# Unrolled attention with batches prepared in groups of four, and column tiles for values and softmax sums

## The chip, the core and the metric

The kernel runs on one core of a Trainium2 chip. The engines are TensorE (PE in the rows; its weight loads are PEld), VectorE (DVE), ScalarE (ACT), GpSimd (POOL) and SyncE (SP), which issues DMAs. Each takes its instructions strictly in the order of the program and waits on semaphores. The metric is the device time of one execution in microseconds (us), lower is better. All data are fp32; a matmul of plain fp32 operands shows in the trace as two records (two weight loads, two matmuls), one on `F32R` data or a transpose as one.

## The reference

The input is x, 16 batches of 128 positions and 128 features, and a context of 16 batches of 77 positions and 96 features.

```python
q = x_ln @ Wq.T + bq          # 16 heads of 8 features
k, v = split(ctx @ Wkv.T + bkv)
att = softmax(q @ k.T / sqrt(8))          # over the 77 context positions, per head
x = x + tanh(g_xattn) * ((att @ v) @ Wo.T + bo)
cur = layernorm(x)
for r in range(4):            # the same four experts, another router each round
    logits = cur @ Wg[r] + bg[r]
    w = softmax of the two largest of four logits, 0 for the others
    cur = cur + sum_e w_e * (gelu(cur @ W1[e] + b1[e]) @ W2[e] + b2[e])   # 128 -> 512 -> 128
x = x + tanh(g_ffn) * cur
```

`x_ln` is the layer norm of x.

## The kernel before

**Preparation.** All 16 batches are prepared first. x is normalised on DVE (`moments`, `normalise`) and transposed on PE (L958); queries (L969), keys (L963) and values (L949) are projected for four batches at a time. The values are then spread over the rows of all heads with a 0/1 matrix `pick` (L978), and DVE masks them into `v_blk` (L691). The last item of DVE's preparation is `q_lo` for the first two batches (L663).

**Attention.** One batch at a time, the body `attend` inside a hardware loop over two batches. PE computes scores for four quadrants of four heads each (L993): `q_hi` and `q_lo` are the high and low halves of the fp32 queries, `k_hi` and `k_lo` those of the keys, three products per quadrant, K of 32 rows. DVE takes the maximum over the 77 positions (L715) and subtracts it (L719), once for each half of the quadrants (`shift`). ACT exponentiates each half (L533). PE transposes the probabilities in 10 tiles of 128 rows (L1002), ACT moves them to `probT` (L507), and PE multiplies them with `v_st`, a weight tile of 128 columns, into `OT` (L1015). DVE sums the probabilities into `den` (L726) and inverts the 16 sums per row (L730); ACT widens them to 128 columns (L513), PE transposes them (L1025), ACT moves that to `rT_sb`, and DVE multiplies (`normalise_o`, L736). PE projects the output (L1033) and DVE adds the residual (L741). In steady state the queue of PE is: scores of batch b+1 first half, five value tiles of b-1, scores second half, projection of b-2, the other value tiles, then the transposes of b. POOL stages the keys of b+2 (three instructions), the values of b (L414), and a sixteenth of the expert weights' low halves.

**Experts.** 64 units (16 steps of 512 positions, 4 experts each): `up` 12 matmuls of 512 columns (L1101 to L1103), ACT `gelu` and `high`, DVE `low` (L801), `down` 12 matmuls (L1121 to L1123), DVE `share` (L811) and `add_share` (L822). `share` needs the router weights, which DVE computes from 16 small matmuls (`logits`, `router`, `weights`), PE transposes, ACT moves, and two DMAs spread over all partitions (`cwb`). In this kernel the first router runs behind `up(0)`.

All order is written out by hand in the code; there is no scheduler. PSUM has 8 banks of 512 columns: in attention the scores take banks 0 to 3, transposed probabilities banks 4 and 5, `OT` 6 and the rest 7.

## Time and profile before

| | us |
|---|---|
| median of 3 runs | 546.52 (546.14 to 546.67) |
| the profiled execution | 545.69 |
| its span, first to last instruction | 544.0 |
| first scores matmul (L993) | 39.89 |
| first expert matmul (L1101) | 148.93 |
| DVE's last `share` (L811) starts | 538.25 |
| PE busy, DVE busy, ACT busy, POOL busy | 498.3, 408.1, 370.6, 79.0 |

The span has three stages: preparation up to the first scores, attention up to the first expert matmul (with the second layer norm at its end), and experts. Busy time of a row is that of the records; back-to-back matmuls overlap in them, so the distance of their starts says what one costs in a stream.

### The profile page before, as it was taken

Reading aid. Unit: us, or ns where it says so; the run is one execution under the profiler, and the core shown is the slowest. Engines: PE = TensorE matmul, PEld = TensorE weight load, DVE = VectorE, ACT = ScalarE, POOL = GpSimd, SP = SyncE. Lnnn points to the kernel's source line nnn. Section 1 sums busy time; section 2 is a strip of 40 time slices with the busy share of each in tenths; the row PEclk is TensorE's granted clock in tenths of the full one; section 3 lists DMA queues with packets and bytes.
Section 4 is the critical chain, followed back from the end, with each engine's and each line's share of the span. In section 5 each row is a group of like instructions: output and inputs, shape, how many; then the busy total and the mean of one; then the engine's idle time right before and its main releaser. Section 6 shows DMA issues by size and latency. Waiting matters only on the chain.

```text
span 544.0 us, 8396 instructions
## 1 busy us (share of the span) xinstructions
PE 498.3 (92%) x2529; PEld 401.7 (74%) x2529; DVE 408.1 (75%) x792; ACT 370.6 (68%) x717; POOL 79.0 (15%) x149
## 2 busy tenths in 40 slices
PE   0967989999679999999999999999999999999996
PEld 0845777777568788878878887887888788788884
DVE  3789888988955887786688778768877876876775
ACT  1434566556466788597778859777885977787873
POOL 3375565664400000000000000000000000000000
PEclk9985999999988999999999999999999999999999
DMA  5500000000004040021003001200400120040001
GB/s 133 162 2 0 2 0 0 0 0 0 2 0 157 0 157 1 1 77 80 2 1 155 2 0 69 89 2 0 157 1 1 74 84 0 1 175 2 19 1 39
DMA packets 13063, 22.39 MB, mean 41 GB/s; under 512 B 5200, under 2 KB 9957, under 8 KB 10981
## 3 DMA queue, kind: packets, MB, share of 16 engines
q1 hardware_dynamic: 9648, 21.42, 10.8%
q10 hardware_dynamic: 3381, 0.55, 0.6%
q8 instruction: 17, 0.28, 0.2%
q14 instruction: 17, 0.14, 0.1%
HBM read 20.79 MB, written 1.18 MB: 40 GB/s over the span
## 4 chain that ended last, share of the span: by engine, by line
PE 68%; DVE 13%; ACT 9%; issue 6%; DMA 2%; ACTq 1%; DVEq 0%
PE ps L1121 8%; PE ps L1123 8%; PE ps L1122 8%; PE ps L1103 8%; PE ps L1102 8%; PE ps L1101 8%; PE ps L1015 7%; ACT g_sb L590 4%; DVE h_lo L801 4%; PE ps L993 4%; PE ps L1002 3%; ACT h_hi L597 2%; ACT probT L507 2%; DMA rows_in<-in_L_xattn_bkv_dram 1%; PE ps L949 1%
## 5 line engine op out<-in xcount | busy, mean ns | idle before, releaser
L801 DVE TENSOR_TENSOR h_lo<-g_sb,h_hi 128x512 fp32r<-128x512 f32 x256 | 170.5, 688 | 88.1 <-ACT h_hi L597 88.1
L590 ACT ACTIVATE g_sb<-ps,cols 128x512 f32<-128x512 f32 x256 | 174.7, 689 | 60.4 <-PE ps L1103 60.0
L597 ACT ACTIVATE h_hi<-g_sb 128x512 fp32r<-128x512 f32 x256 | 154.8, 634 | 0.0
L1121 PE MATMUL ps<-h_hi,w_hi 128*128 128x512 f32 x256 | 103.3, 404 | 0.0
L1101 PE MATMUL ps<-x_hi,w_hi 128*128 128x512 f32 x256 | 101.9, 398 | 0.8 <-DVE x_lo L795 0.8
L1103 PE MATMUL ps<-x_hi,w_lo 128*128 128x512 f32 x256 | 102.1, 399 | 0.0
L1123 PE MATMUL ps<-h_hi,w_lo 128*128 128x512 f32 x256 | 102.0, 399 | 0.0
L1102 PE MATMUL ps<-x_lo,w_hi 128*128 128x512 f32 x256 | 101.4, 396 | 0.0
L1122 PE MATMUL ps<-h_lo,w_hi 128*128 128x512 f32 x256 | 101.3, 396 | 0.0
L811 DVE SCALAR_TENSOR_TENSOR contrib<-ps,cols,cwb 128x512 f32<-128x512 f32 x64 | 47.8, 746 | 13.6 <-PE ps L1123 8.4
L1101 PEld LDWEIGHTS ps<-x_hi,w_hi 128*128 128x128 f32 x256 | 48.5, 189 | 12.4 <-issue 1.0
L1102 PEld LDWEIGHTS ps<-x_lo,w_hi 128*128 128x128 f32 x256 | 48.4, 189 | 12.1
L1103 PEld LDWEIGHTS ps<-x_hi,w_lo 128*128 128x128 f32 x256 | 48.5, 189 | 11.8
L1123 PEld LDWEIGHTS ps<-h_hi,w_lo 128*128 128x128 f32 x256 | 48.5, 189 | 11.8
L1122 PEld LDWEIGHTS ps<-h_lo,w_hi 128*128 128x128 f32 x256 | 48.5, 190 | 11.3
L1121 PEld LDWEIGHTS ps<-h_hi,w_hi 128*128 128x128 f32 x256 | 48.4, 189 | 10.6
L507 ACT ACTIVATE probT<-ps 128x512 f32<-128x512 f32 (+1 forms) x48 | 23.6, 525 | 35.2 <-PE ps L1002 34.4
L1015 PE MATMUL ps<-probT,v_st 128*128 128x128 f32 (+1 forms) x320 | 43.6, 285 | 0.3 <-issue 0.2
L822 DVE TENSOR_TENSOR cur<-cur,contrib 128x512 f32<-128x512 f32 x64 | 43.9, 685 | 0.1
L1015 PEld LDWEIGHTS ps<-probT,v_st 128*128 128x128 f32 (+1 forms) x320 | 39.2, 196 | 3.4 <-issue 2.2
L715 DVE TENSOR_REDUCE mx<-ps 128x8 f32<-128x616 f32 x32 | 24.6, 769 | 7.9 <-PE ps L993 7.9
L533 ACT ACTIVATE prob<-shifted 128x616 f32<-128x616 f32 x32 | 21.2, 707 | 12.5 <-DVE shifted L719 12.5
(129 smaller groups left out, 503.3 us busy)
## 6 DMA issues: line engine op xcount, KB each, us to landing
cwb<-cw_rows SPq DMA_DIRECT2D x16, 1024.0 KB, 5.9
x_sb<-in_x_dram SPq DMA_DIRECT2D x4, 256.0 KB, 9.1
w_in<-in_L_ffn_W_dram SPq DMA_DIRECT2D x1, 1024.0 KB, 8.0
out_dram<-xn SPq DMA_DIRECT2D x4, 256.0 KB, 2.3
ctx_sb<-in_ctx_dram ACTq DMA_DIRECT2D x1, 462.0 KB
cw_rows<-cwT SPq DMA_DIRECT2D x8, 16.0 KB, 1.4
wq_in<-in_L_xattn_Wq_dram SPq DMA_DIRECT2D x1, 64.0 KB, 2.7
bv_row<-in_L_xattn_bkv_dram ACTq DMA_DIRECT2D x1, 64.0 KB, 9.7
```

Source lines behind the costliest of these rows:

```text
L590: nc.scalar.activation(g_sb[:, k, :], ps[:, k, :], ACT.Gelu_apprx_tanh, bias=b1_c[:, e * NF + k:e * NF + k + 1]).then_inc(gelu_done, 1)
L597: nc.scalar.activation(h_hi[:, u % 2, k, :], g_sb[:, k, :], ACT.Copy).then_inc(hi_done, 1)
L801: nc.vector.tensor_tensor(h_lo[:, u % 2, k, :], g_sb[:, k, :], h_hi[:, u % 2, k, :].bitcast(F32), ALU.subtract).then_inc(lo_done, 1)
L811: nc.vector.scalar_tensor_tensor(out=contrib[:, u % 2, :], in0=ps[:, YB + u % 2, :], scalar=b2_c[:, e:e + 1], in1=cwb[:, i % NC, e, :], op ...
L822: nc.vector.tensor_tensor(cc, cc, contrib[:, u % 2, :], ALU.add).then_inc(added, 1)
L1015: t = mm(OT, v_st[0:n, s, c * P:(c + 1) * P], probT[0:n, c, :], start=c == 0, stop=c == PT - 1)
L1101: mm(ps[:, k, :], w1_hi[:, w], x_hi[:, c, :], start=True, stop=False)
L1102: mm(ps[:, k, :], w1_hi[:, w], x_lo[:, c, :], start=False, stop=False)
L1103: mm(ps[:, k, :], w1_lo[:, w], x_hi[:, c, :], start=False, stop=True).then_inc(w1_done, 1)
L1121: mm(yb, w2_hi[:, w], hh, start=k == 0, stop=False)
L1122: mm(yb, w2_hi[:, w], hl, start=False, stop=False)
L1123: m = mm(yb, w2_lo[:, w], hh, start=False, stop=k == NF - 1)
```

## The change

- The two-batch loop becomes 16 written-out batches.
- Only the first four batches' queries and keys are prepared ahead. The group of the next four is prepared beside the attention of the current four: of the four steps r = 0 to 3 in a group, r = 0 transposes the context, r = 1 projects keys and transposes x, r = 2 projects queries and the first third of the values, r = 3 the other two thirds. These PE pieces ("jobs") write to banks 4 and 5 in turn with the transposed probabilities, and each waits until the reader of the bank's last content is through.
- Values are projected directly in the rows in which they are used: a quadrant's 308 rows (4 heads of 77) make three tiles of 103, 103 and 102 rows (`KC`, `RP`), so 12 tiles a batch instead of 10. The spreading with `pick` and POOL's copy are gone; DVE masks straight into `v_st` (`stage_v`). The bias of the values goes into the output bias instead.
- `weigh_values` is 12 matmuls with 32 weight columns each, into the 32 PSUM rows of their quadrant, and 12 more with the 0/1 weights `row_head`, which give the softmax sums already in the right rows. DVE takes the reciprocal of a 128x128 tile from PSUM and multiplies; the sums over `prob`, the widening, the transpose and the move of `rT` are gone.
- Layer norms after the first group run on POOL, except their moments; the first router runs in steps 13 to 15 of attention, and the second layer norm of groups 0 to 2 too. The last group's follows inside the experts' first units.
- The broadcast of the values' bias to all partitions by DMA is gone; x's first quarter is loaded first, the context in four parts.

In the code before, a DVE queue of one batch of attention (the second, between preparation and loop):

```order
L715 TENSOR_REDUCE mx<-ps 128x8
L719 TENSOR_TENSOR shifted<-ps,mx 128x616
L663 TENSOR_TENSOR q_lo<-qT,q_hi 128x128
L726 TENSOR_REDUCE den<-prob 128x16
L730 RECIPROCAL rden<-den 128x16
L715 TENSOR_REDUCE mx<-ps 128x8
L719 TENSOR_TENSOR shifted<-ps,mx 128x616
L736 TENSOR_TENSOR oT_sb<-ps,rT_sb 128x128
```

Now step r = 2 of a group on DVE and the start of r = 3:

```order
L704 TENSOR_REDUCE mx<-ps 128x8
L708 TENSOR_TENSOR shifted<-ps,mx 128x616
L725 SCALAR_TENSOR_TENSOR x_sb<-ps,tgates,x_sb 128x128
L681 SCALAR_TENSOR_TENSOR q_lo<-ps,cols,q_hi 128x512
L704 TENSOR_REDUCE mx<-ps 128x8
L708 TENSOR_TENSOR shifted<-ps,mx 128x616
L715 RECIPROCAL rT_sb<-ps 128x128
L719 TENSOR_TENSOR oT_sb<-ps,rT_sb 128x128
L691 TENSOR_TENSOR v_st<-ps,row_head 103x16x16
L704 TENSOR_REDUCE mx<-ps 128x8
L708 TENSOR_TENSOR shifted<-ps,mx 128x616
```

The low half of four batches' queries (L681) now stands ahead of the second `shift`, and the mask of the values (L691) ahead of the next batch's first `shift`.

PE, the second batch of attention before:

```order
L993 MATMUL ps<-k_hi,q_hi 128x308 x2
L993 MATMUL ps<-k_lo,q_hi 128x308 x2
L993 MATMUL ps<-k_hi,q_lo 128x308 x2
L1015 MATMUL ps<-probT,v_st 128x128 x5
L1025 MATMUL ps<-ident,bv_row 128x128
L993 MATMUL ps<-k_hi,q_hi 128x308 x2
L993 MATMUL ps<-k_lo,q_hi 128x308 x2
L993 MATMUL ps<-k_hi,q_lo 128x308 x2
L1015 MATMUL ps<-probT,v_st 128x128 x5
L1002 MATMUL ps<-ident,prob 128x128 x9
```

PE in step r = 2 of a group now, from the end of its first scores half to the second group of transposes:

```order
L1016 MATMUL ps<-k_hi,q_lo 128x308 x2
L1043 MATMUL ps<-probT,v_st 32x128 x12
L1048 MATMUL ps<-probT,row_head 32x128 x12
L1028 MATMUL ps<-ident,prob 103x128 x2
L1028 MATMUL ps<-ident,prob 102x128
L1028 MATMUL ps<-ident,prob 103x128
L989 MATMUL ps<-xnT,wT 128x512
L1016 MATMUL ps<-k_hi,q_hi 128x308 x2
L1016 MATMUL ps<-k_lo,q_hi 128x308 x2
L1016 MATMUL ps<-k_hi,q_lo 128x308 x2
L1028 MATMUL ps<-ident,prob 103x128
```

The first third of the transposes and the query projection now stand between the values and the second half of the scores. The rest of the transposes (8), the output projection of the batch before (L1055) and a values job (L997) follow.

The diff, cut to its core:

```diff
+        def between(b):
+            c, r = b // TC + 1, b % TC
+            first, second = [], []
+            if b == 0:
+                first.append((("V", 0, 0), "dve"))
+                second += [(("V", 0, 1), "dve"), (("V", 0, 2), "dve")]
+            if c < NC:
+                first += [[(("CTX", c), "act")], [(("K", c), "act")], [(("Q", c), "dve")], [(("V", c, 1), "dve")]][r]
+                second += [[], [(("XN", c), "act")], [(("V", c, 0), "dve")], [(("V", c, 2), "dve")]][r]
+            if r == TC - 1 and c >= 2:
+                second.append((("XT", c - 2), "act"))
+            if b == B - 3:
+                second.append((("LG", 0), "router"))
+            if b == B - 1:
+                second.append((("CWT", 0), "cwT"))
+            return first, second
...
+            for b in range(B):
+                c, r = b // TC, b % TC
+                if r == 0 and 2 <= c + 1 < NC:
+                    rstd_of(0, c + 1)
+                    normalise(0, c + 1)
+                if r == 2 and 1 <= c:
+                    rstd_of(1, c - 1)
+                    normalise(1, c - 1)
+                if b + 2 < B:
+                    stage_k(b + 2)
+                add_bias(b)
+                if W_AT <= b < W_AT + 8:
+                    split_w(b - W_AT)
+            rstd_of(1, NC - 1)
+            normalise(1, NC - 1)
...
-            def attend(b, s, first=False, scores=True, queries=True):
-                if queries:
-                    stage_q(b + 2, s)
-                split_w(b)
-                if not first:
-                    move_rT(b - 1)
-                for g in range(NG):
-                    move_pt(b, g)
-                widen_rden(b)
-                if scores:
-                    exponentials(b + 1, 0)
-                    exponentials(b + 1, 1)
...
+            for b in range(B):
+                c, r = b // TC + 1, b % TC
+                exponentials(b, 0)
+                move_pt(b, 0)
+                if c < NC:
+                    if r == 0:
+                        move_ctx(c)
+                    if r == 1:
+                        move_k(c)
+                    if r == 2:
+                        stage_q(c)
+                exponentials(b, 1)
+                move_pt(b, 1)
+                move_pt(b, 2)
+                if c < NC and r == 1:
+                    move_xn(c)
+                if r == TC - 1 and c >= 2:
+                    move_cur(c - 2)
+                if W_AT <= b < W_AT + 8:
+                    split_w(b - W_AT)
+                if b == B - 2:
+                    gate(0)
+            move_cwT(0)
...
-            def denominators(b):
-                dve.wait_ge(exp_done, 2 * b + 2)
-                nc.vector.tensor_reduce(den[:, :], prob[:, :].rearrange("p (h m) -> p h m", m=M), AX.X,
-                                        ALU.add).then_inc(den_done, 1)
-                dve.wait_ge(den_done, b + 1)
-                dve.wait_ge(rw_done, b)
-                nc.vector.reciprocal(rden[:, :], den[:, :]).then_inc(rden_done, 1)
-            def attend(b, s, scores=True, queries=True, values=True, residual=True, sums=True):
-                if scores:
-                    shift(b + 1, 0)
-                if queries:
-                    stage_q(b + 2, s)
-                if sums:
-                    denominators(b)
-                if scores:
-                    shift(b + 1, 1)
-                if residual:
-                    add_residual(b - 2)
-                if values:
-                    normalise_o(b - 1)
...
+            def low_q(c):
+                dve.wait_ge(q_hi_done, c + 1)
+                nc.vector.scalar_tensor_tensor(out=q_lo[:, c % 2, :], in0=bank(("Q", c)), scalar=bq_c[:, 0:1],
+                                               in1=q_hi[:, c % 2, :].bitcast(F32),
+                                               op0=ALU.add, op1=ALU.subtract).then_inc(job_dve, 1)
+            def stage_v(c, k):
+                written(dve, ("V", c, k))
+                if c >= 2:
+                    dve.wait_ge(pv_done, TC * (c - 1))
+                n = rows_of[k]
                 nc.vector.tensor_tensor(
+                    v_st[0:n, c % 2, k, :, :, DH * k:DH * k + PW].rearrange("p b q w -> p (b q) w"),
+                    bank(("V", c, k))[0:n, 0:TC * NQ * PW].rearrange("p (b w) -> p b w", w=PW),
+                    row_head[0:n, k, k:k + 2, :].rearrange("p h d -> p (h d)").unsqueeze(1)
+                    .to_broadcast([n, TC * NQ, PW]), ALU.mult).then_inc(job_dve, 1)
             def normalise_o(b):
+                dve.wait_ge(pv_done, b + 1)
+                nc.vector.reciprocal(rT_sb[:, :], acc(b)[:, L:2 * L]).then_inc(rec_done, 1)
+                dve.wait_ge(rec_done, b + 1)
+                if b >= 2:
+                    dve.wait_ge(wo_done, b - 1)
+                nc.vector.tensor_tensor(oT_sb[:, b % 2, :], acc(b)[:, 0:L], rT_sb[:, :], ALU.mult).then_inc(oT_ready, 1)
...
+            for b in range(B):
+                c, r = b // TC + 1, b % TC
+                shift(b, 0)
+                if b >= 2:
+                    add_residual(b - 2)
+                if b == 0:
+                    written(dve, "BO")
+                    dve.wait_ge(bo_gated, 1)
+                    nc.vector.scalar_tensor_tensor(out=bo_row[:, :], in0=bank("BO")[:, 0:D], scalar=tgates[:, 0:1],
+                                                   in1=bo_in[:, :], op0=ALU.mult, op1=ALU.add).then_inc(job_dve, 1)
+                    dve.wait_ge(fill_done, 1)
+                    dve.wait_ge(c_ready, 5)
+                    stage_v(0, 0)
+                if c < NC and r == 2:
+                    low_q(c)
+                if c < NC and r == 3:
+                    stage_v(c, 1)
+                shift(b, 1)
+                if b >= 1:
+                    normalise_o(b - 1)
+                if b == 0:
+                    stage_v(0, 1)
+                    stage_v(0, 2)
+                if c < NC and r == 2:
+                    stage_v(c, 0)
+                if c < NC and r == 3:
+                    stage_v(c, 2)
+                if r == 3 and 1 <= c < NC - 1:
+                    moments(0, c + 1)
+                if r == 1 and c >= 2:
+                    moments(1, c - 2)
+                if r == 0 and c >= 3:
+                if b == B - 3:
+                    router(0)
+                if b == B - 2:
+                    weights(0)
...
-            def attend(b, s, logits=True, values=True, project=True, probs=True):
-                for q in range(NQ):
-                    if logits and q % 2 == 0:
-                        scores(b + 1, 1 - s, q // 2)
-                    if q == 2 and project:
-                        project_o(b - 2)
-                    if values:
-                        weigh_values(b - 1, 1 - s, *PVS[q])
-                    if q == 1 and values:
-                        transpose_rden(b - 1, first=not project)
-                if probs:
-                    for g in range(NG):
-                        transpose_probs(b, g)
...
+                for t in range(TC):
+                    m = mm(bank(key)[0:n, t * NQ * PW:(t + 1) * NQ * PW].rearrange("p (q w) -> p q w", q=NQ),
+                           ctxT[:, TC * c + t, :, :].rearrange("p i m -> p (i m)")[:, lead[k]:lead[k] + n],
+                           wT[0:C, 2, :].rearrange("p (q w) -> p q w", q=NQ)[:, :, DH * k:DH * k + PW],
+                           start=True, stop=True)
+                m.then_inc(job_mm, 1)
+            def weigh_values(b):
+                c = b // TC
+                moved(pe, ("PT", b, 2))
+                moved(pe, ("V", c, 2))
+                if b == 0:
+                    moved(pe, "BO")
+                if b >= 2:
                     pe.wait_ge(x1_done, b - 1)
+                for k in range(KC):
+                    n = rows_of[k]
+                    for q in range(NQ):
+                        mm(acc(b)[32 * q:32 * q + 32, 0:L], v_st[0:n, c % 2, k, b % TC, q, :],
+                           probT[0:n, KC * q + k, :], start=k == 0, stop=k == KC - 1)
+                for k in range(KC):
+                    n = rows_of[k]
+                    for q in range(NQ):
+                        t = mm(acc(b)[32 * q:32 * q + 32, L:2 * L], row_head[0:n, k, :, :].rearrange("p h d -> p (h d)"),
+                               probT[0:n, KC * q + k, :], start=k == 0, stop=k == KC - 1)
+                t.then_inc(pv_done, 1)
...
+            for b in range(B):
+                c, r = b // TC + 1, b % TC
+                if b + 1 < B:
+                    scores(b + 1, 0)
+                if b >= 1:
+                    weigh_values(b - 1)
+                transpose_probs(b, 0)
+                if b == 0:
+                    project_v(0, 0)
+                if c < NC:
+                    if r == 0:
+                        transpose_ctx(c)
+                    if r == 1:
+                        project_k(c)
+                    if r == 2:
+                        project_q(c)
+                    if r == 3:
+                        project_v(c, 1)
+                if b + 1 < B:
+                    scores(b + 1, 1)
+                transpose_probs(b, 1)
+                transpose_probs(b, 2)
+                if b >= 1:
+                    project_o(b - 1)
+                if b == 0:
+                    project_v(0, 1)
+                    project_v(0, 2)
+                if c < NC:
+                    if r == 1:
+                        transpose_xn(c)
+                    if r == 2:
+                        project_v(c, 0)
+                    if r == 3:
+                        project_v(c, 2)
+                if r == TC - 1 and c >= 2:
+                    transpose_x(c - 2)
+                if b == B - 3:
+                    logits(0)
+                if b == B - 1:
+                    transpose_weights(0)
...
+        def router_at(u):
+            q = u // (2 * E) + 1
+            at = u % (2 * E)
+            late = 1 if q == 1 else 0
+            if q >= PAIRS:
+                return q, False, False, False, False, False
+            return (q, at == 1 + 2 * late, at == 2 + 2 * late, at == 3 + 2 * late, at == 3 + 2 * late,
+                    at == 5 + late)
```

## Rows read from the trace of the kernel before

**Rows 1.** Windows: from:to, length, busy PE, PEld, DVE, ACT, POOL, clock.
```profile
0.00:39.90 39.90, 21.95 (x107) 17.77 (x107) 25.43 (x65) 13.32 (x26) 20.27 (x35) 0.96 0.39 101
39.90:148.90 109.00, 95.27 (x732) 77.21 (x733) 95.89 (x195) 60.95 (x162) 58.74 (x114) 0.94 0.00 1
148.90:175.50 26.60, 23.19 (x105) 18.98 (x106) 15.62 (x39) 16.47 (x30) 0.00 (x0) 0.87 0.21 80
175.50:223.20 47.70, 46.91 (x211) 37.81 (x210) 36.08 (x67) 36.79 (x67) 0.00 (x0) 1.00 0.12 45
```

**Rows 2.** Timeline of preparation: start us, us, engine, line, idle before.
```profile
11.50 0.45 PE L930 MATMUL ps<-ident,wq_in 128*128 128x128 f32 x1 [11.50 <-DMA wo_in<-in_L_xattn_Wo_dram]
...
12.29 0.87 DVE L648 BATCH_NORM_STATS2 stats<-x_sb 128x6 f32<-128x128 f32 x4 [7.63 <-DMA x_sb<-in_x_dram]
...
13.19 0.38 DVE L651 BATCH_NORM_AGGREGATE mv<-stats 128x2 f32<-128x6 f32 x4
```

**Rows 3.** DVE groups by line: count, busy us, mean ns, idle before.
```profile
L811 DVE SCALAR_TENSOR_TENSOR contrib<-ps,cols,cwb 128x512 f32<-128x512 f32 x64 | 47.8, 746 | 13.6 <-PE ps L1123 8.4 <-DMA cwb<-cw_rows 5.3
...
L719 DVE TENSOR_TENSOR shifted<-ps,mx 128x616 f32<-128x616 f32 x32 | 25.6, 800 | 2.2
L715 DVE TENSOR_REDUCE mx<-ps 128x8 f32<-128x616 f32 x32 | 24.6, 769 | 7.9 <-PE ps L993 7.9
...
L691 DVE TENSOR_TENSOR v_blk<-ps,row_head 128x512 f32<-128x512 f32 x9 | 5.6, 680 | 1.2 <-PE ps L978 1.2
...
L736 DVE TENSOR_TENSOR oT_sb<-ps,rT_sb 128x128 f32<-128x128 f32 x16 | 4.5, 281 | 0.4 <-PE ps L1015 0.4
L730 DVE RECIPROCAL rden<-den 128x16 f32<-128x16 f32 x16 | 4.0, 253 | 0.6
...
L691 DVE TENSOR_TENSOR v_blk<-ps,row_head 80x384 f32<-80x384 f32 x1 | 0.5, 540 | 0.0
```

**Rows 4.** ACT groups by line.
```profile
L533 ACT ACTIVATE prob<-shifted 128x616 f32<-128x616 f32 x32 | 21.2, 707 | 12.5 <-DVE shifted L719 12.5
L507 ACT ACTIVATE probT<-ps 128x512 f32<-128x512 f32 x32 | 17.5, 595 | 34.4 <-PE ps L1002 34.4
...
L558 ACT ACTIVATE qT<-ps,cols 128x512 f32<-128x512 f32 x4 | 2.5, 684 | 0.0
```

**Rows 5.** Timeline of PE in preparation.
```profile
24.91 2.24 PE L963 MATMUL ps<-ctxT,wT 96*128 96x308 f32 x8
...
26.98 3.60 PE L969 MATMUL ps<-cur,wT 128*128 128x512 f32 x8
```

**Rows 6.** Timeline of PE in one steady batch of attention.
```profile
98.93 0.41 PE L993 MATMUL ps<-k_hi,q_hi 32*128 32x308 f32 x2
...
102.03 1.28 PE L1015 MATMUL ps<-probT,v_st 128*128 128x128 f32 x10
103.15 1.04 PE L1002 MATMUL ps<-ident,prob 128*128 128x128 f32 x8
```

**Rows 7.** Timeline of PE: first router, from its first matmul to up(1).
```profile
153.71 0.25 PE L1088 MATMUL ps<-wg_s,x_hi 128*128 128x8 f32 x1
...
155.49 0.48 PE L1101 MATMUL ps<-x_hi,w_hi 128*128 128x512 f32 x1
```

**Rows 8.** Timeline of DVE: first router to first share.
```profile
157.48 0.18 DVE L839 TENSOR_TENSOR lga<-ps,bg_row 128x32 f32<-128x32 f32 x1
...
160.08 0.19 DVE L864 SCALAR_TENSOR_TENSOR half_d<-sel_sum,lg 128x32 f32<-128x32 f32 x1
...
171.66 0.75 DVE L811 SCALAR_TENSOR_TENSOR contrib<-ps,cols,cwb 128x512 f32<-128x512 f32 x1 [5.26 <-DMA cwb<-cw_rows]
```

**Rows 9.** DMA issues on the page: KB, median us to landing.
```profile
bv_row<-in_L_xattn_bkv_dram ACTq DMA_DIRECT2D x1, 64.0 KB, 9.7
```

**Rows 10.** Windows at the fall of TensorE's granted clock.
```profile
35.30:39.85 4.55, 0.00 (x0) 0.00 (x0) 4.55 (x3) 0.00 (x0) 4.34 (x1) 0.63 0.00 0
36.50:53.50 17.00, 9.69 (x53) 7.33 (x53) 16.06 (x22) 5.72 (x14) 9.20 (x14) 0.50 0.00 0
```

More of the change, by code:

```diff
@@ new lines, in flamingo_gated_block, with next_job, moved @@
+        turn = [0]
+        def next_job(key, reader):
+            job(key, reader, TB + turn[0] % 2)
+            turn[0] += 1
+        for b in range(B):
+            first, second = between(b)
+            next_job(("PT", b, 0), "act")
+            for key, reader in first:
+                next_job(key, reader)
+            next_job(("PT", b, 1), "act")
+            next_job(("PT", b, 2), "act")
+            for key, reader in second:
+                next_job(key, reader)
+        def moved(eng, key):
+            reader, n = jobs[key][1:3]
+            if reader == "act":
+                eng.wait_ge(job_act, n)
+            elif reader == "dve":
+                eng.wait_ge(job_dve, n)
+            elif reader == "router":
+                eng.wait_ge(gate_step, 2)
+            else:
+                eng.wait_ge(cwT_moved, 1)
@@ L480, in _ @@
[L480 to L489 removed]
+            act.dma_start(rows_in[NCOL - 3:NCOL - 2, :], bq.unsqueeze(0)).then_inc(rows_ld, 16)
@@ L708, in _, with shift @@
             mx_v = mx[:, :].rearrange("p (q h) -> p q h", q=NQ)
-            def shift(b, half, first=False):
+            def shift(b, half):
                 two = slice(2 * half, 2 * half + 2)
@@ L760, in _ @@
-            moved(dve, JOBS - 1)
-            dve.wait_ge(xres_step, 2)
-            shift(0, 0, first=True)
-            shift(0, 1, first=True)
-            attend(0, 0, values=False, residual=False)
-            attend(1, 1, residual=False)
-            with dve.Fori(1, B // 2 - 1) as j:
-                attend(2 * j, 0)
-                attend(2 * j + 1, 1)
-            attend(B - 2, 0, queries=False)
-            attend(B - 1, 1, scores=False, queries=False)
-            for c in range(NC - 1):
-                dve.wait_ge(x1_done, TC * (c + 1))
-                moments(x1_sb, 1, c)
```

859 lines of the change are left out of this document (379 added, 480 removed).

## The prediction

> **What bounds it now.** I read the page first, then the chain of waits, a table of windows by stage, and the timeline of one batch. The windows [rows 1] split the span: 39.9 us of preparation, 109.0 us of attention, then experts. In attention PE is busy 95.3 us and DVE 95.9 us of 109: both near full, neither alone the bound. In the preparation PE is busy only 21.9 us of 39.9, and the profile's chain runs through a DMA, PE and DVE one after the other. Here is what the change aims at: the weights landed only at 11.5 us, x at 12.3 us [rows 2]. In the experts one window of eight units takes 47.7 us with PE busy 46.9 us, PE-bound. From up(0) at 148.93 to DVE's last `share`, right behind the last matmul, at 538.25 (the table of times) 389.3 us pass; eight times 47.7 are 381.6, so 7.7 us are lost at the start, where `share` waits for the router weights.
>
> **The steady batch, with the durations of the rows.** Let v be the time of the 24 value and sum matmuls. I count from the start of the first scores half in step b of PE's queue. DVE: a `shift` is 0.77 + 0.80 = 1.57, value mask 256 columns 0.40 (0.68 at 512 and 0.54 at 384, so 1.1 ns a column), the low half of queries 0.75 as L811, residual and multiply 0.28 each [rows 3]. ACT: exponential 0.71, move of 512 columns 0.60, queries 0.68 [rows 4]. PE: keys 8 records in 2.24, 0.26 each, so 0.52 a group; queries 8 in 3.60, 0.43 each, 0.86 a group [rows 5]. The pair of score matmuls in two row tiles starts in the same hundredth; the next instructions start 0.62 after the half's first, so a half costs 0.62. 10 value records start 0.11 apart (1.28 less 0.28 over 9), 8 transposes 0.11 apart, and ACT's move starts 0.64 after the first of four [rows 6]. The router's 16 matmuls take 1.78 from first to successor, 0.11 each although only 8 columns wide [rows 7]; a values job (8 records, 64 columns) is therefore 0.88.
>
> PE then runs: scores 0 to 0.62, values to 0.62+v, four transposes to 1.08+v. ACT moves them until 1.86+v, and only then comes the second exponential in its queue, to 2.55+v. The other eight transposes run until 3.5+v, the projection until 3.75+v. DVE has the reciprocal in this time, then the next first `shift`, ready at about 2.65+v plus the reciprocal. So a step without preparation takes 3.8+v if that reciprocal is below 1.1. What leaves (DVE's sums and small reciprocal, ACT's widening and move of `rT`, PE's transpose of it, POOL's copy of the values) gives nothing beyond this, since a step is set by the replies just listed and not by an engine's total. The two transposes more than before (12 in place of 10) are in the 1.08+v and 3.5+v.
>
> **v.** No row shows a column tile of 32 weight columns. There are 24 matmuls of two records, 48. Ends: one at a time, 48 x 0.11 = 5.33; four tiles at once, 12 x 0.11 = 1.33. I take pairs: PE issues in order, the second record of a matmul needs the same tile as the first, and so only it and the first of the next quadrant overlap: 24 x 0.11 = 2.67. This is nearest to the score pair [rows 6], where tiles do run side by side. Before, the same work was 20 records, 2.2 us. The Trainium skill (TensorE: Matmul & The Clock Gate, Part 3) gives 2.38 times for three column tiles of 512 columns; it would make v about 2.2 as an estimate and the sum 566, and its rule that matmuls keep program order at start and end supports the pairs.
>
> **The reciprocal** of 128x128 from PSUM: 16 columns took 0.25 [rows 3]. Ends: 0.28, as a multiply of that width, and 2.0, eight times the row. I take 1.0, halfway; at 2.0 each step is 0.9 longer, 13 us in all.
>
> **Preparation beside attention.** What matters is which reply stands in whose queue. Step r = 0: the context move (0.7) stands ahead of ACT's second exponential: 4.5+v. r = 1: keys likewise, and the transposes of x wait for the bank of the second move: 4.9+v. r = 2: queries on PE until 1.94+v, ACT's high half until 2.85+v, DVE's low half until 3.6+v, and only then the second `shift`, to 5.15+v, since it is behind it. Scores, exponential and transposes follow: the second group of transposes starts at 5.95+v, the third ends at 6.87+v, and the values job needs the second's bank, free at 7.2+v, and ends at 8.1+v. DVE masks it (8.7+v) and then makes the next first `shift`: 10.2+v before PE's next step can begin. r = 3: values job to 2.0+v, mask 2.6+v, second `shift` 4.15+v, transposes to 5.87+v, second values job 7.1+v, mask 7.7+v, moments 1.25 (0.87 + 0.38 [rows 2]) and `shift`: 10.4+v, or 9.2+v in the third group, which has no moments.
>
> Sum: b = 0: 10 (three values jobs, same pattern). Three r = 1: 14.7. Three r = 2: 30.6. r = 3: 30.0. b = 4 and 8: 9.3 (`split_x` at 8). b = 12: 4.8. b = 13: logits until 5.7+v, router 2.8 (157.48 to 160.27 [rows 8]), `shift`: 10.2+v. b = 14 and 15 with the weights and the last transposes: 11.8+v. Together 121.4 + 14v; at v = 2.67 that is 158.8. Of it 55 us are waits of the kind just shown, over 3.8+v a step.
>
> **When it starts.** The first attention transposes need the weights on chip: 11.5 before [rows 2]. The broadcast of the values' bias took 9.7 us to land on the queue beside them [rows 9]; it is gone, so I take 7.0 (between 4.3, when the last is issued, and 11.5). From there, at 1.2 GHz, as the length of the first transpose shows (0.45 alone [rows 2]; eight later 1.04 [rows 6], so 0.27 each with starts 0.11 apart), PE and ACT alternate: weights 2.4, context move 0.8, keys 1.05, transposes 0.85, move 0.85, queries 1.7, high and low halves 1.7, scores 1.1, `shift` 1.6: together 12.1, so 19.1. Half the clock in b = 0 adds 3. Up(0) starts at 19.1 + 158.8 + 3 = 181 against 148.9: +32. Staying cold longer is bounded below. POOL has 2.3 us keys, up to 3.8 us normalise and 1.5 us weight halves in a step; it has a whole step ahead, so I cost it at nothing; without that cover up to 1 us in four steps.
>
> **Experts.** The first `share` came at 171.66 after 5.3 us of waiting for `cwb` [rows 8]. Now that transfer starts at up(0): 7.7 is won, less about 1 for ACT's table load. Logits leave, 1.9; the last batch's values and projection enter, 2.9. Net -5.7.
>
> Sum: 545.7 + 32 - 5.7 = 572; the median is 0.8 above the profiled execution, so **573**. Own range 560 to 586.
>
> **Rivals.**
> A. Column tiles do not overlap: v = 5.33, and 15 times 2.66 more, 40: 613. For it: the values row shows 0.11 a record at 128 weight columns, and nothing shows less. Against: the score pair.
> B. Four tiles at once, v = 1.33: 20 less, 553. For it the row tiles; against, two records to a matmul.
> C. The granted clock falls in the waits. In the 4.55 us from 35.3 PE had no work, and from 36.5 to 53.5 its clock was 0.50, which is 1.2 GHz [rows 10]. PE waits here 3.3 us in each r = 2. If six or seven steps run their PE work (3 us more each) at 1.2 GHz, 12 us: 585. The Trainium skill (TensorE: Matmul & The Clock Gate, Part 1) says that an idle PE is throttled to half; the trace agrees, 0.50.
> D. The other side, faster. The waits of r = 2, r = 3, b = 0 and 13 hide: if replies reach DVE while it is idle anyway, 40 of those 55 us vanish, and 27 would be the point from which it decides. Then 533: attention about 119 us from 19, with preparation 20 us shorter than before. For it: DVE has about 91 us of work in it (16 times 3.14 + 1.28 + 0.28, and 16 of preparation and router). Against: its queue is strict, and the `shift` stands behind the reply in every one of these steps.
>
> **Chances.** Forecast 0.36, A 0.21, B 0.14, C 0.13, D 0.16. Less than 0.2% either way is no change that can be measured: 0.02, between B's lower end and D. Faster 0.16 from D, slower 0.82. The range for 8 in 10 leaves out D and the upper part of A: 546 to 614.
>
> **What would show it.** Right: the value records of two quadrants overlap, about 2.7 us from first to last; DVE's idle time ahead of L681 and L691 with PE or ACT as releaser, together over 25 us; first scores at 17 us; up(0) near 181; the first `share` without a long wait. Wrong: a batch of r = 2 or 3 below 9 us, a v near 5.3 or below 1.5, a reciprocal of over 1.2 us, up(0) before 155, or POOL's keys as releaser of the scores.

## The result, and the profile after

The changed kernel takes **582.76 us** (median of 4 executions, 580.87 to 585.05) against 546.33 for the kernel before: ratio 1.067, interval 1.063 to 1.071. It is slower, inside the range, 10 us above the 573 forecast. The span of the profiled execution is 581.1 us against 544.0; up(0), the experts' first matmul, starts at 200.40 instead of 148.93 (+51.5), and from there to the end pass 380.7 us instead of 395.1 (-14.4).

The windows of the changed kernel, columns as in [rows 1]: up to the start of step b = 1, from there to up(0), then two of the experts; then attention in pieces of 24 us. Batch 0's attention lies in the first window, since its first scores stand at 15.46:

```profile
0.00:32.10 32.10, 18.22 (x83) 13.27 (x83) 13.03 (x34) 8.84 (x17) 18.25 (x40) 1.00 0.43 123
32.10:200.40 168.30, 125.73 (x1232) 102.37 (x1232) 84.77 (x176) 59.03 (x105) 66.06 (x96) 0.75 0.01 1
200.40:227.00 26.60, 26.60 (x169) 21.74 (x168) 19.85 (x39) 24.39 (x43) 6.82 (x6) 1.00 0.21 81
260.57:307.19 46.62, 46.62 (x211) 37.83 (x209) 35.41 (x66) 37.13 (x68) 0.00 (x0) 1.00 0.12 46
...
56.00:80.00 24.00, 18.02 (x168) 15.47 (x168) 11.34 (x26) 6.47 (x11) 6.96 (x10) 0.66 0.01 1
104.00:128.00 24.00, 18.62 (x172) 15.73 (x172) 12.75 (x26) 7.71 (x14) 10.58 (x15) 0.66 0.00 1
```

Two things are to be seen. DVE, near full in the attention of before (95.9 of 109.0 us [rows 1]), now works 84.8 of 168.3 us: it has less work and waits for half the time. And the granted clock of TensorE is 0.75 in the mean from step 1 on, so about half of it runs at 1.2 GHz, against 0.94 before. The 1.00 at the start can't be taken from that column: until 43 us the records last as at 1.2 GHz, the first scores pair of a half 0.62 us where it later takes 0.41. With 1.2 GHz up to 43 us the mean from step 1 on would be 0.71:

```profile
18.41 0.62 PE L1016 MATMUL ps<-k_hi,q_hi 32*128 32x308 f32 x2 [1.80 <-DVE shifted L708]
...
42.76 0.62 PE L1016 MATMUL ps<-k_hi,q_hi 32*128 32x308 f32 x2
...
49.70 0.41 PE L1016 MATMUL ps<-k_hi,q_hi 32*128 32x308 f32 x2 [3.10 <-DVE shifted L708]
```

In the experts PE has no gap, and eight units take 46.62 us instead of 47.7.

The waits of the changed kernel from 18 to 201 us (engine, what waited <- what ended it: us in total, times, longest):

```profile
ACT probT L561 <- PE ps L1028: 70.8, 44, 4.4
...
DVE v_st L691 <- PE ps L997: 42.3, 12, 5.0
PE ps L1016 <- DVE shifted L708: 38.5, 16, 4.9
...
DVE q_lo L681 <- ACT q_hi L544: 14.8, 3, 5.0
```

DVE waits 57 us for the operands of its replies (L691, L681), and PE 38.5 us for `shifted`. How the one becomes the other stands in the timeline of a step r = 2 (start, us, [idle before <- releaser]):

```profile
45.58 1.02 PE L989 MATMUL ps<-xnT,wT 128*128 128x512 f32 x2
46.64 0.69 ACT L544 ACTIVATE q_hi<-ps,cols 128x512 fp32r<-128x512 f32 x1 [0.27 <-PE ps L989]
47.36 0.75 DVE L681 SCALAR_TENSOR_TENSOR q_lo<-ps,cols,q_hi 128x512 fp32r<-128x512 f32 x1 [4.99 <-ACT q_hi L544]
48.03 0.79 DVE L704 TENSOR_REDUCE mx<-ps 128x8 f32<-128x616 f32 x1
48.85 0.80 DVE L708 TENSOR_TENSOR shifted<-ps,mx 128x616 f32<-128x616 f32 x1
49.70 0.41 PE L1016 MATMUL ps<-k_hi,q_hi 32*128 32x308 f32 x2 [3.10 <-DVE shifted L708]
...
50.55 2.00 PE L1028 MATMUL ps<-ident,prob 128*103 128x128 f32 x8
...
54.01 0.42 DVE L691 TENSOR_TENSOR v_st<-ps,row_head 103x256 f32<-103x256 f32 x1 [3.17 <-PE ps L997]
54.35 0.79 DVE L704 TENSOR_REDUCE mx<-ps 128x8 f32<-128x616 f32 x1
55.18 0.80 DVE L708 TENSOR_TENSOR shifted<-ps,mx 128x616 f32<-128x616 f32 x1
...
56.12 0.41 PE L1016 MATMUL ps<-k_hi,q_hi 32*128 32x308 f32 x2 [2.15 <-DVE shifted L708]
```

DVE stands 4.99 us before `q_lo`; the scores that its `shift` needs had been ready all that time, and PE then waits 3.10 us for the `shift`. The transposes that follow (L1028, eight) take 2.00 us, twice the 1.04 of [rows 6]: PE's clock has fallen in its own wait.

The value and sum matmuls, 24 and 24 records, twice in the same trace, at the low clock and at the full:

```profile
129.07 1.51 PE L1043 MATMUL ps<-probT,v_st 103*32 103x128 f32 x24
130.35 1.51 PE L1048 MATMUL ps<-probT,row_head 103*32 103x128 f32 x24
131.79 0.54 PE L1028 MATMUL ps<-ident,prob 128*103 128x128 f32 x1
...
173.31 0.86 PE L1043 MATMUL ps<-probT,v_st 103*32 103x128 f32 x24
173.99 0.84 PE L1048 MATMUL ps<-probT,row_head 103*32 103x128 f32 x24
174.76 0.68 PE L1028 MATMUL ps<-ident,prob 128*103 128x128 f32 x4
```

From the first to the next group v is 2.72 us at 1.2 GHz and 1.45 us at 2.4 GHz, 0.030 a record in the mean. The records do not start evenly, but in fours, as many as there are column tiles: those of the full clock up to 173.36 us, then up to 173.48:

```profile
173.31 0.32 PE L1043 MATMUL ps<-probT,v_st 103*32 103x128 f32 x4
...
173.31 0.43 PE L1043 MATMUL ps<-probT,v_st 103*32 103x128 f32 x8
```

Four start within 0.02 us, the next four 0.11 to 0.13 us after them, and so on to the end; at 1.2 GHz the fours stand 0.21 us apart. Of the 15 groups of attention, ten ran at the low clock (2.59 to 2.72 us), four at the full, and the last took 3.02 us; together they took 35.7 us.

At the start the weights are used at 5.74 us (7.0 forecast; 11.50 before [rows 2]). The first `share` starts at 212.98 without a DMA wait (5.26 before [rows 8]):

```profile
5.74 0.45 PE L948 MATMUL ps<-ident,wq_in 128*128 128x128 f32 x1 [5.74 <-DMA wo_in<-in_L_xattn_Wo_dram]
...
212.98 0.74 DVE L760 SCALAR_TENSOR_TENSOR contrib<-ps,cols,cwb_even 128x512 f32<-128x512 f32 x1
```

### The profile page after: what moved, and what is told of

The parts are those of the page before. It is cut to its first block, busy times and chain, and to the rows that moved or that the text cites. A ratio compares the mean times of both kernels' runs of the same rounds, so it can differ in the third digit from the quotient of the medians.

```text
span 581.1 us, 8998 instructions
## 1 busy us (share of the span) xinstructions
PE 519.5 (89%) x3039; PEld 419.8 (72%) x3039; DVE 381.9 (66%) x733; ACT 366.9 (63%) x652; POOL 91.1 (16%) x142
## 4 chain that ended last, share of the span: by engine, by line
PE 86%; DVE 6%; issue 3%; ACT 2%; POOL 2%; DMA 0%; SPq 0%; POOLq 0%; DVEq 0%; ACTq 0%
PE ps L1118 10%; PE ps L1105 10%; PE ps L1107 10%; PE ps L1106 10%; PE ps L1120 10%; PE ps L1119 10%; PE ps L1028 7%; PE ps L1016 3%; PE ps L1043 3%; PE ps L1048 3%; DVE shifted L708 2%; DVE mx L704 2%; PE ps L997 2%; PE ps L1083 1%; PE ps L1082 1%
## 5 line engine op out<-in xcount | busy, mean ns | idle before, releaser
L561 ACT ACTIVATE probT<-ps 103x512 f32<-103x512 f32 x48 | 28.2, 597 | 70.8 <-PE ps L1028 70.8
L1016 PE MATMUL ps<-k_hi,q_hi 32*128 32x308 f32 x64 | 16.2, 517 | 40.6 <-DVE shifted L708 38.5
L1028 PE MATMUL ps<-ident,prob 128*103 128x128 f32 (+1 forms) x192 | 44.6, 395 | 6.8 <-ACT prob L553 6.7
L553 ACT ACTIVATE prob<-shifted 128x616 f32<-128x616 f32 x32 | 22.8, 712 | 43.8 <-DVE shifted L708 43.8
L1028 PEld LDWEIGHTS ps<-ident,prob 128*103 128x103 f32 (+1 forms) x192 | 34.4, 238 | 17.0 <-issue 11.8
L1016 PEld LDWEIGHTS ps<-k_hi,q_hi 32*128 32x128 f32 x64 | 7.7, 238 | 50.5 <-issue 30.1
```

The costliest lines, as they stand in the source:

```text
L1016: t = mm(ps[:, SC + q, 0:HM], qs[rows, c % 2, at], ks[rows, b % 2, :], start=n == 0, stop=n == len(passes) - 1)
L1028: t = tr(bank(key)[0:n, k * L:(k + 1) * L], prob[:, b % 2, at:at + n], ident[:, :])
```

## The experiments

The code of each edit is cut to its core. `fill(b, n)` issues n matmuls of `ident` by `ident` into an unused quarter of batch b's accumulator bank; their result is not read.

**1. Replies where their operand has long been written (e_later).**

```
 # DVE, step b (c: next group)
 shift(b, 0); add_residual(b - 2)
-if b == 0: stage_v(0, 0)
-if r == 2: low_q(c)
-if r == 3: stage_v(c, 1)
+if b == 1: stage_v(0, 1); stage_v(0, 2)
+if r == 3: stage_v(c, 0)
+if r == 0: stage_v(c - 1, 2)
 shift(b, 1); normalise_o(b - 1)
-if b == 0: stage_v(0, 1); stage_v(0, 2)
-if r == 2: stage_v(c, 0)
-if r == 3: stage_v(c, 2)
+if b == 0: stage_v(0, 0)
+if r == 2: low_q(c)
+if r == 3: stage_v(c, 1)
```

> The changed kernel with DVE's replies to the preparation moved and nothing else: q_lo, the second third of the value staging and the first of group 0 stand behind normalise_o, where their operand has long been written, and the other two thirds stand one batch later, behind the next first shift. Theory (the growth of the attention part is waits for replies in strict queues, and the low clock follows from them): DVE's waits ahead of q_lo and the value staging, 62 us in the changed kernel, fall below 10; PE's waits for shifted scores fall by about as much; up(0) starts at 130 to 150 us instead of 200.4 and the whole takes 512 to 535. Rival (the attention part is bound by work or by the exponentials and transposes, and the replies only fill time that would be lost anyway): up(0) stays above 185 and the time at 568 or more.

Measured: 547.57 us, ratio to before 1.003 (1.001 to 1.004); up(0) at 160.0. The waits fall nearly as the theory has them: DVE's ahead of L691 and L681 from 57.1 us to 7.8 and 3.7, so 11.5 and not below 10, PE's for `shifted` from 38.5 to 7.8. Another order of 15 instructions on one queue (three `q_lo`, twelve masks) gives back 35 us, the recovered clock included (0.80 against 0.75). But the gain forecast was too large by 12 us or more: up(0) did not come by 150. The trace shows why. GpSimd and PE from 85 us, then the windows that follow:

```profile
85.51 1.04 POOL L426 TENSOR_TENSOR rstd<-veps,minus_half 128x4 f32<-128x4 f32 x1
86.65 3.32 POOL L434 TENSOR_SCALAR xn<-x_sb,mv,rstd 128x128 f32<-128x128 f32 x4
89.94 0.70 POOL L448 TENSOR_TENSOR k_f<-kT,head_mask 128x308 f32<-128x308 f32 x1
...
91.37 0.83 POOL L452 TENSOR_TENSOR k_lo<-k_f,k_hi 128x308 fp32r<-128x308 f32 x1
...
92.31 0.62 PE L1017 MATMUL ps<-k_hi,q_hi 32*128 32x308 f32 x2 [3.88 <-POOL k_lo L452]
```

```profile
86.00:92.00 6.00, 1.36 (x12) 1.15 (x10) 4.25 (x7) 3.26 (x7) 5.82 (x8) 0.98 0.00 0
92.00:98.00 6.00, 5.69 (x60) 4.27 (x60) 1.74 (x5) 0.60 (x1) 4.56 (x8) 0.50 0.00 0
98.00:104.00 6.00, 5.76 (x31) 4.53 (x34) 4.01 (x11) 3.39 (x7) 0.00 (x0) 0.50 0.01 3
104.00:110.00 6.00, 5.82 (x60) 3.79 (x60) 1.28 (x3) 2.10 (x5) 5.60 (x8) 0.60 0.00 1
```

The keys of batch b+2 stand behind four normalisations on GpSimd; PE waits 3.88 us for them once, and then runs 12 us at 0.50 and most of six more, though 95 % busy. So one late reply is paid twice. That is the next experiment's subject.

**2. The clock alone (e_warm).** The order of the changed kernel, with idle matmuls in PE's waits:

```
 # PE, step b
+if c < NC: fill(b, 8 if r == 2 else 6 if r == 3 else 0)      # 6 at b = 0
 scores(b + 1, 1)
 ...
 project_v(c, 2); transpose_x(c - 2); logits(0)
+if c < NC: fill(b, 6 if r == 2 else 10 if r == 3 else 0)     # 10 at b = 0, 14 at b = 13
```

> The changed kernel with idle TensorE matmuls of 128x128 put where PE waits: 8 and 6 of them ahead of the second half's scores in the steps with r=2 and r=3, 6 and 10 behind them, 16 in the step of batch 0 and 14 in that of batch 13. Their result is not read. Theory of the low clock (rival C of the prediction: the clock falls in the waits, and half of the 48 value and sum records run at 2.7 us instead of 1.45): the granted clock of 32 to 201 us rises from 0.75 to above 0.95, the steps behind the waits lose 2 to 3 us each, up(0) comes at 165 to 180 and the time is 548 to 565. Rival (the waits alone set the pace; the clock falls where PE waits anyway): time 580 or more, by the filler that overruns the waits up to 595, with the clock near 1 all the same.

Measured: 561.39 us, 1.029 (1.027 to 1.031), 21.4 below the changed kernel; up(0) at 176.9, both inside what the theory gave; the clock, 0.94, missed its 0.95 by little. The rival's 580 is excluded.

```profile
32.10:177.00 144.90, 120.59 (x1457) 101.81 (x1456) 85.75 (x177) 57.95 (x105) 66.06 (x96) 0.94 0.01 2
```

Every second half aside, the starts of four steps (r = 0, 1, 2, 3) here:

```profile
65.08 0.41 PE L1016 MATMUL ps<-k_hi,q_hi 32*128 32x308 f32 x2 [1.03 <-DVE shifted L708]
...
71.14 0.41 PE L1016 MATMUL ps<-k_hi,q_hi 32*128 32x308 f32 x2
...
77.66 0.41 PE L1016 MATMUL ps<-k_hi,q_hi 32*128 32x308 f32 x2
...
89.65 0.41 PE L1016 MATMUL ps<-k_hi,q_hi 32*128 32x308 f32 x2 [0.76 <-DVE shifted L708]
...
101.59 0.41 PE L1016 MATMUL ps<-k_hi,q_hi 32*128 32x308 f32 x2 [0.65 <-DVE shifted L708]
```

In these 37 us the clock was 1.00 throughout. The steps last 6.1, 6.5, 12.0 and 11.9 us. The prediction's formulas give, with v = 1.45, 5.95, 6.35, 11.65 and 11.85. In the changed kernel the same four steps last 9.3, 10.5, 13.3 and 14.7 (starts at 70.88, 80.18, 90.70, 103.96, 118.70). So the model of waits was right at full clock in these four steps, and the difference is the clock.

**3. The router's gate (e_gate),** the one part of the experts' change that the prediction did not speak of, alone in the kernel before:

```
-if u % (2 * E) == 2: gate(q)
+if u % (2 * E) == 3: gate(q)
-if u % (2 * E) == 4: move_cwT(q)           # and transpose_weights(q) on PE
+if u % (2 * E) == 5: move_cwT(q)
```

> The kernel before with one thing of the change in it: in the experts, the gate on ACT stands behind unit 3 of 8 instead of 2, and the transpose and the move of the routing weights behind unit 5 instead of 4. Theory (the changed kernel's experts are 8 us faster than forecast because ACT no longer waits for DVE's half_d, 24.8 us in 7 waits before, of which about 1.1 us per 8 units reached PE): the distance from one logits group to the next falls from 47.70 to 46.6 us and the time by 7 to 8 us, to 538.5 to 539.5. Rival (the experts' gain comes from something else, the last batch's attention inside them or the bias broadcast): the time stays within 1 us of 546.3.

Measured: 539.33 us, 0.989 (0.987 to 0.991), 6.6 lower; six groups of eight units take 46.69 us each in the mean (logits start at 169.64 and 449.79). Waits from 169 to 538 us, first before, then in e_gate:

```profile
ACT g_sb L590 <- PE ps L1103: 57.4, 47, 2.8
ACT th L601 <- DVE half_d L864: 24.8, 7, 3.5
PEld ps L1110 <- DVE cw L876: 8.5, 7, 1.2
...
PE ps L1110 <- DVE cw L876: 5.5, 7, 0.8
```

```profile
ACT g_sb L590 <- PE ps L1103: 72.4, 61, 2.8
```

The lines of `th` and L1110 are gone. What PE itself lost before was the wait for `cw` ahead of its transpose, 0.79 of the 1.01 us per eight units. The kernel moves two replies at once, the gate on ACT's queue and the transpose on PE's, so it does not show what each is worth alone; one unit's delay of both is worth 6.6 of the 14.4 us.

**4. The order of the column tiles (e_tiles).**

```
-for k in range(KC):
-    for q in range(NQ): mm(acc[32 * q: ...], v_st[.. k ..], ...)
+for q in range(NQ):
+    for k in range(KC): mm(acc[32 * q: ...], v_st[.. k ..], ...)
```

> The changed kernel with the loops of the value and the sum matmuls exchanged: the four column tiles outside, the three row blocks inside, so that three consecutive matmuls go to one 32-column tile before the next tile begins. Theory (a matmul of one column tile overlaps only with neighbours in other tiles, 48 records in 1.45 us at full clock): 48 records now take 4 to 5.3 us at full clock, and the time grows by 30 to 58 us, to 610 or more. Rival (the overlap does not hang on the order, the queue of issued matmuls is deep enough): 1.3 to 1.6 us at full clock and a time within 3 us of 582.8.

Measured: 589.24 us, 1.080 (1.077 to 1.083), 6.5 above the changed kernel; neither number was met. At full clock the 48 records of one batch:

```profile
82.12 1.26 PE L1043 MATMUL ps<-probT,v_st 103*32 103x128 f32 x20
...
83.47 1.24 PE L1048 MATMUL ps<-probT,row_head 103*32 103x128 f32 x20
84.64 0.68 PE L1028 MATMUL ps<-ident,prob 128*103 128x128 f32 x4
```

2.52 us instead of 1.45, 0.053 a record in the mean. The first records of this group, up to 82.31 us and up to 82.40:

```profile
82.12 0.41 PE L1043 MATMUL ps<-probT,v_st 103*32 103x128 f32 x2
...
82.12 0.55 PE L1043 MATMUL ps<-probT,v_st 103*32 103x128 f32 x4
```

They start at 82.12, 82.26, 82.37 and 82.37. The starts of the whole group fit one pattern: a tile's six records stand 0.11 to 0.13 us apart, and the next tile begins 0.25 us after the one before, beside its third record. That the tiles do run side by side shows without the pattern: six records of 103 rows have started before the first of 102 rows, and a tile has only four of 103. So a record in the tile of the one before costs 0.11 us here too, as with 128 weight columns; 5.33 did not come out because even in this order about two tiles run at once.

In the profiled executions the 15 groups took 51.4 us instead of 35.7, but up(0) came only 4.1 us later (204.5). Steps 5 and 9, both r = 1, now ran their groups at the full clock (2.5 us, before 2.72 at the low) and lasted 7.6 us instead of 10.5, and the mean clock of the execution rose from 0.925 to 0.944. So the clock gave a part back in this trace; that it gave all of it back was not tested.

**5. Only the first reply of a step (e_first).**

```
-if b == 0: stage_v(0, 0)            # ahead of shift(b, 1)
-if r == 2: low_q(c)
-if r == 3: stage_v(c, 1)
 shift(b, 1); normalise_o(b - 1)
+if b == 0: stage_v(0, 0)
+if r == 2: low_q(c)
+if r == 3: stage_v(c, 1)
 # stage_v(c, 0), stage_v(c, 2) stay behind
```

> The changed kernel with only the first reply of each step moved: q_lo, the second third of the value staging and the first of group 0 stand behind normalise_o instead of ahead of the second shift, and still ahead of the second reply of the same step. Theory (a reply ahead of the second shift costs what DVE waits there, up to 5.4 us for q_lo, and PE's second half of scores with it; the second reply still holds the next batch's first shift): about half of what e_later gave back, up(0) at 172 to 185 and 553 to 567. Rival (only one wait per step is on the path, and the second reply holds as much alone): up(0) at 195 or later and 577 or more.

Measured: 564.15 us, 1.034 (1.031 to 1.036), up(0) at 181.2: 18.6 of the 35 us. Both replies of a step are on the path, each with about half.

**6. The keys first on GpSimd (e_pool),** e_later and

```
+stage_k(b + 2); add_bias(b)
 if r == 0: rstd_of(0, c + 1); normalise(0, c + 1)
 if r == 2: rstd_of(1, c - 1); normalise(1, c - 1)
-stage_k(b + 2); add_bias(b)
```

> The kernel of e_later with one more order turned round, on GpSimd: the staging of k for batch b+2 and the bias of batch b stand ahead of rstd and the four normalisations, not behind them. Theory (what is left of the stalls in e_later comes from GpSimd: PE waited 3.9 us at 92.3 and 2.4 us at 74.0 for k_lo, each behind 4.5 us of rstd and normalisation, and behind each such wait the clock stood at 0.50 for up to 20 us): PE's waits for k go below 1 us, the clock of the steps from 74 to 110 us is 1.00, up(0) comes 10 to 18 us earlier, at 142 to 150, and the time is 530 to 538. Rival (GpSimd has no slack, its work only moves, or another wait such as the exponentials takes its place): up(0) at 156 or later and 543 or more.

Measured: 532.03 us, 0.975 (0.973 to 0.977), 15.5 below e_later; up(0) at 144.3. The theory's numbers hold in all but one point: from 86 to 92 us the clock was 0.72, not 1.00. The profiled execution, to which up(0) and the clock belong, is the fastest of the five (526.9; the others 531.7 to 532.8).

**7. The first router in parts (e_best), and idle matmuls where 0.7 us of wait are left (e_full).**

```
 # DVE
-if b == B - 3: router(0)
-if b == B - 2: weights(0)
+if b == B - 2: lga, lg behind add_residual(b - 2); the rest behind normalise_o(b - 1)
+if b == B - 1: weights(0)                # ACT: gate(0) in step B - 1
 # PE: transpose_weights(0) behind up(0)
```

> The kernel of e_pool with the first router taken apart as well: the two additions that read the logits' bank stand behind the first shift of batch 14, the rest of the router behind normalise_o in the same step, the tanh one step later, the weights behind the last normalise_o, and PE transposes them behind up(0) instead of ahead of it. Theory (the stretch of the last three batches, 122 to 160 us in e_later, holds DVE waits of 5.6 us for the logits and 3.9 us for the tanh and 3.2 us of router ahead of the next batch's shift, and the low clock behind them): up(0) another 7 to 12 us earlier than in e_pool and the time lower by as much, 520 to 530, below 545.9 of the kernel before by 3 to 5 %. Rival (the router's time is only moved into the experts, where the first share waits for its weights): up(0) earlier, but the distance from up(0) to the end longer by as much, and the time within 2 us of e_pool's.

Measured: four executions of 516.4 to 530.2 us, median 524.8, their mean clock 0.995 in the shortest and 0.960 in the longest. Up(0) of the profiled one came at 141.5, 2.8 us earlier than in e_pool, not 7 to 12; the clock stood at 0.50 from 86 to 92 and from 116 to 128 us, where e_pool's means were 0.72 and 0.83. So the size of this part stayed open here. e_full puts 3 idle matmuls ahead of the second transposes of every step, and 4 at the end of steps r = 0 and of batch 13:

> The kernel of e_best with idle 128x128 matmuls where PE still waits 0.7 to 1.2 us: three of them ahead of the probabilities' second transposes in every step, four at the end of the steps with r=0 and of batch 13. Their result is not read. Theory (what is left is the low clock: in e_best 86 to 98 us and 115 to 132 us stood at 0.50, and its runs spread from 516 to 530 with the luck of it; 3 fillers of 0.22 us fit into a wait of 0.7): the granted clock of 32 us to up(0) is 0.97 or more, up(0) comes at 128 to 135 and the time is 510 to 518, with runs within 3 us of each other. Rival (PE is the bound of these steps, so that 3 x 0.22 us of filler a step is added, 15 x 0.66 = 10 us, and eats what the clock gives): 522 to 530.

Measured: **517.54 us**, 0.951 (0.947 to 0.954) of the kernel before; up(0) at 133.5. Its executions spread over 5.7 us, not 3, and the clock does not explain that: two of 521.0 and 521.1 us show 0.998, as do two of 515.4 and 516.0.

```profile
32.00:133.00 101.00, 97.25 (x1289) 80.55 (x1288) 81.29 (x171) 54.84 (x104) 66.25 (x96) 1.00 0.01 2
```

PE is busy 97 of these 101 us at the full clock. Some 13 us of that are idle matmuls (64 of 0.22 us in all), so it is not the bound of PE's real work. To settle the router's part, the same idle matmuls without it:

> The kernel of e_full without the parting of the first router: e_pool with the same idle matmuls (three ahead of the second transposes of every step, four at the end of the steps with r=0 and of batch 13; their result is not read). It settles what the parting is worth, which e_pool and e_best could not, since the luck of the clock differed between them. Theory (router and tanh ahead of the shifts of batches 14 and 15 cost their waits and 3.2 us of DVE): up(0) 6 to 11 us later than the 133.5 of e_full, time 523 to 529. Rival (the parting was worth nothing, the 7 us between e_pool and e_best were the clock): up(0) within 2 us of 133.5 and the time within 2.5 us of 517.5.

Measured: 524.78 us, 0.962 (0.958 to 0.967), up(0) at 142.4: the parting of the router is worth 8.9 us of up(0) and 7.2 us of time. The theory holds. The clock still differs (0.94 against 1.00), so this is the price of the router's waits together with the low clock; the two are not parted.

All together. The time is the median; up(0) and the mean clock from about 32 us (before: 39.9) to up(0) are those of the profiled execution:

| kernel | us | up(0) | clock |
|---|---|---|---|
| before | 546.3 | 148.9 | 0.94 |
| changed | 582.8 | 200.4 | 0.75 |
| + idle matmuls in its waits (e_warm) | 561.4 | 176.9 | 0.94 |
| changed, first replies later (e_first) | 564.2 | 181.2 | 0.73 |
| all replies later (e_later) | 547.6 | 160.0 | 0.80 |
| + keys first (e_pool) | 532.0 | 144.3 | 0.91 |
| + router parted (e_best) | 524.8 | 141.5 | 0.88 |
| e_pool + idle matmuls (e_pool_fill) | 524.8 | 142.4 | 0.94 |
| router parted + idle matmuls (e_full) | 517.5 | 133.5 | 1.00 |

## Why the prediction came out as it did

**Right.** That the change slows the kernel because DVE's replies stand ahead of its `shift` in a strict queue: 57 us of DVE's waits ahead of L691 and L681 (over 25 forecast), and taking the order away gives 35 us (e_later). The steps' formulas, within 0.4 us each at full clock (e_warm). First scores at 15.5 (17), first `shift` done at 18.4 (19.1), reciprocal 0.95 us (1.0), values mask 0.42 (0.40), no wait at the first `share`.

**"I take pairs", v = 2.67: wrong.** Four tiles run at once, as rival B says: 1.45 us at full clock. That makes 14v smaller by 17 us. The argument, that a matmul's second record needs the first's tile and so only pairs overlap, fails: the records start in fours, 0.11 us from one four to the next. The rule of order that the prediction cites for the pairs does not help it either: in e_tiles records of the next tile start while some of the tile before are still to start. Rival A had the price of a record in its own tile right (0.11); that tiles do not overlap was wrong in both orders. A sign of being wrong, v below 1.5, came true at the full clock, and the sign of being right, about 2.7 us from first to last, at the low clock, for a reason other than pairs. The 15 groups took 35.7 us where the sum has 37.4: in this term the error and the low clock nearly cancel. (The sum counts v 14 times, rival A 15 times; steps 1 to 15 have such matmuls, so one v, 2.7 us, is missing without a reason given.)

**Rival C was no rival but part of the outcome, and priced at half.** I gave it 12 us for six or seven steps; at 3 us a step, its own figure, that would be 18 to 21. The clock was low in half of attention, also in the steps r = 0 and 1, which have little wait themselves: they follow r = 3 and run at the clock that its waits left. Taken away, it gives 23.5 us of up(0). Forecast and measurement of attention from the first `shift`: 161.8 and 182.0 us. With the v of full clock, 121.4 + 20.3 = 141.7 and the 3 us of cold start; the other 37 us are the clock and what I had not counted. The cold start itself lasts to 43 us, over steps 0 and 1, and not over b = 0 alone. e_warm still needs 158.3 (176.9 less 18.6), 13.6 more than 144.7: batch 0 takes 16.0 where the forecast has 10 and the 3 of the start (16 idle matmuls stand in it), the third group takes 5.7 us more than the formulas (its clock was 0.72 from 102 to 120 us), the last four steps 3.6 and the first two groups 1.3. How much of these is the clock was not tested.

**"I cost it at nothing" (GpSimd): right in this kernel, wrong one change later.** PE waited 2.1 us for keys in all, once; "POOL's keys as releaser of the scores" was listed as a sign of being wrong, but this is too small to count. Once DVE's waits were gone, the order on GpSimd cost 15.5 us (e_pool), where the prediction's "without that cover up to 1 us in four steps" left out the clock behind it.

**Experts: -5.7 forecast, -14.4 measured.** The step that failed is one that isn't there: the list of what the change moves misses that `router_at` puts gate and transpose one unit later. It is worth 6.6 us (e_gate). The remaining 7.8, by subtraction, are the start of the experts, where I had 5.7.

**Rival D** asked whether the replies' waits hide. In this order they don't. Its end, 119 us of attention and 533 us, lies near what the reordered kernels reach (e_pool 532.0, e_full 115 us of attention), but not by its own count: e_pool's attention lasts 126 us, and its experts are faster than forecast. Of the 119, 14v is 37; with v = 1.45 it would be 102, which no kernel here reaches.

The sum landed within 10 us because an error of 17 us (v) and one of 9 (experts), both too high, stand against 37 us of the clock and the rest that were not counted. The direction rests on the waits and is shown; the closeness is luck.

## What to carry to other kernels

When an engine with a strict queue serves both the main loop and a preparation beside it, put each reply behind an instruction of the main loop that comes no earlier than the reply's operand; list for every wait what stands behind it, on all queues that take part (here DVE, then GpSimd, 35 and 16 us; gate and transpose on ACT and PE, 7 us). Price a wait of TensorE at its length and, on top, at the low clock of what follows: a wait of 3.9 us was followed by 12 us and more at half clock. Three idle matmuls in a wait of 0.7 us are cheap, and are worth trying once the order is right: the medians fell by 7.3 us (e_pool to e_pool_fill), the shortest executions by 3.9, and by 1.0 from e_best to e_full. As far as four to six executions show, they mostly take away the longer ones. In the wrong order idle matmuls only gave back part (e_warm).

## What the runs showed of the hardware that I had not expected

- Column tiles of 32, fp32, 103 rows by 128 columns: with consecutive matmuls in different tiles, four records start within 0.02 us, and the next four 0.11 us later (2.4 GHz) or 0.21 us later (1.2 GHz). In one tile records stand 0.11 us apart, as they do with 128 weight columns. With three matmuls in a row to one tile the next tile still starts 0.25 us after the one before, so that 48 records take 2.52 us instead of 1.45. The Trainium skill (TensorE: Matmul & The Clock Gate, Part 1) states about 56 ns from start to start for 128 columns at the full clock, measured with bf16; the 0.11 us of an fp32 record here is twice that.
- The clock stays at 0.50 for 12 us in which PE is busy at 95 % (e_later, 92 to 104 us).
- Which of its waits lets the clock fall differs between kernels with the same order up to there, and between executions of one kernel: 516 to 530 us for e_best. With the waits filled the executions spread over 5.7 us instead of 14 (six against four); the shortest are alike, 515.4 and 516.4.
